# The order of the two down-projections and the last unit in a mixture-of-experts stage

## What was changed

On TensorE the first half's down-projection moves from behind the fourth unit to between the third and the fourth. On ScalarE the first half's three tiles of y are written ahead of the fourth gelu, the second half's two behind it.

```diff
+            def give(e0, h, dma0, half):
+
+                c0, c1 = HALF[half]
+                act.wait_ge(S["gate_ok"], e0 + (h + 1))
+                act.wait_ge(S["outB_done" if half else "outA_done"], e0 + (h + 1))
+                if half == 0 and later(e0):
+                    act.wait_ge(S[f"shared{h}"], dma0 * CH)
+                for c in range(c0, c1):
+                    last_y = nc.scalar.activation(y[:, h, c, :], bank[6 + half][:, (c - c0) * D:(c - c0 + 1) * D],
+                                                  ACT.Copy, scale=m_g[:, h, c:c + 1])
+                last_y.then_inc(S["y_ready"], 1)
+
             def expert(e0, h, units0, dma0, last=False):
                 for u in range(UNITS):
+                    if u == UNITS - 1:
+                        give(e0, h, dma0, 0)
                     half = u // FC
...
-                act.wait_ge(S["gate_ok"], e0 + (h + 1))
-                for half, (c0, c1) in enumerate(HALF):
-                    act.wait_ge(S["outB_done" if half else "outA_done"], e0 + (h + 1))
-                    if half == 0 and later(e0):
-                        act.wait_ge(S[f"shared{h}"], dma0 * CH)
-                    for c in range(c0, c1):
-                        last_y = nc.scalar.activation(y[:, h, c, :], bank[6 + half][:, (c - c0) * D:(c - c0 + 1) * D],
-                                                      ACT.Copy, scale=m_g[:, h, c:c + 1])
-                    last_y.then_inc(S["y_ready"], 1)
+                give(e0, h, dma0, 1)
...
                     unit(e, h, units0, dma0, 0, f)
                 if not last:
                     turn_window(e0 + (h + 1), 1 - h, dma0 + (16 + 16 * h))
-                for f in range(FC):
-                    unit(e, h, units0, dma0, 1, f)
-                for half in range(2):
-                    down(e, h, units0, dma0, half)
+                unit(e, h, units0, dma0, 1, 0)
+                down(e, h, units0, dma0, 0)
+                unit(e, h, units0, dma0, 1, 1)
+                down(e, h, units0, dma0, 1)
```

## What the kernel has to compute

```
logits = xf @ Wg;  top_vals, top_idx = top_k(softmax(logits), 2)
inp  = rows of each expert, at most 640 of 128 values
hid  = einsum('ech,ehf->ecf', inp, W_in)          # 128 -> 512
a, g = split(hid, 2)
hid  = gelu(a) * g                                # 256
out_e = einsum('ecf,efh->ech', hid, W_out)        # 256 -> 128
y    = sum over a token's two experts of out_e * gate
x    = x + tanh(g_ffn) * y
```

## Where the time went without the edit

| | |
|---|---|
| median of 3 runs | 254.25 us (254.07 to 257.88) |
| span of the profiled execution | 256.3 us |
| busy: PE, DVE, POOL, ACT | 175.8, 179.0, 146.2, 126.3 us |
| POOL L474, sends of `shares`, 35 | 34.7 us, 991 ns each |
| PE L944, down-projection, 160 | 20.3 us, 279 ns each |
| ACT L655, y, 40 | 12.0 us, 366 ns each |
| stretch of the experts | about 180 to 243 us |

### Its profile

One profiled execution on the slowest core, in us unless ns is written; L12 is line 12 of the kernel. 1 busy time (PEld: TensorE's weight loads), 2 busy tenths in 40 slices (PEclk: granted clock), 3 DMA queues, 4 the chain that ended last, 5 costly groups with the idle time before them and its releaser, 6 DMA issues.

```text
span 256.3 us, 4199 instructions
## 1 busy us (share of the span) xinstructions
PE 175.8 (69%) x1091; PEld 155.2 (61%) x1091; DVE 179.0 (70%) x656; ACT 126.3 (49%) x409; POOL 146.2 (57%) x149
## 2 busy tenths in 40 slices
PE   2764898998998989966877230002999999997000
PEld 1464777887887878855756220001998999986000
DVE  2889849999999999987768782000587788783264
ACT  4265175778786779652734405002465566664000
POOL 4564992186565776641287878750037777777600
PEclk9999799999999999979555555555699999999555
DMA  6999500000000000000011011113044544511778
GB/s 188 229 393 397 201 1 0 3 0 1 1 4 0 0 0 0 0 0 0 12 46 54 33 56 54 44 54 109 0 136 154 157 158 154 150 44 41 239 216 239
DMA packets 23186, 22.86 MB, mean 89 GB/s; under 512 B 2729, under 2 KB 17413, under 8 KB 23169
## 3 DMA queue, kind: packets, MB, share of 16 engines
q1 hardware_dynamic: 16629, 16.24, 19.9%
q0 software_dynamic: 2304, 4.33, 5.2%
q10 hardware_dynamic: 4236, 2.10, 3.0%
HBM read 11.36 MB, written 11.83 MB: 90 GB/s over the span
## 4 chain that ended last, share of the span: by engine, by line
PE 37%; issue 15%; DVE 14%; POOL 13%; DMA 10%; ACT 8%; POOLq 1%; DVEq 1%; SPq 0%; ACTq 0%
POOL windows L453 9%; PE bank L775 6%; PE bank L776 5%; PE bank L777 5%; PE bank L944 5%; PE bank L735 4%; ACT probs L532 3%; DVE rhn L1097 2%; DMA shares<-y,idx 2%; PE bank L745 2%; DMA late<-y,idx 2%; DMA late_in<-late 2%; POOL shares L474 2%; PE bank L761 2%; DMA x_tok<-in_x_dram 2%
## 5 line engine op out<-in xcount | busy, mean ns | idle before, releaser
L474 POOL DMA_INDIRECT shares<-y,idx x35 | 34.7, 991 | 29.9 <-ACT y L655 21.3
L453 POOL DMA_INDIRECT windows<-rows_sb,dest x32 | 33.0, 1031 | 14.5 <-issue 14.5
L775 PE MATMUL bank<-winT_hi,w_in_hi 128*128 128x384 f32 (+1 forms) x64 | 22.6, 353 | 3.0 <-DVE winT_lo L1385 1.9
L917 PE MATMUL bank<-ident,win 128*128 128x128 f32 x40 | 6.3, 292 | 24.6 <-DMA win<-windows 24.6
L532 ACT ACTIVATE probs<-bank,nmax,rstd_c 77x128 f32<-77x128 f32 x48 | 21.3, 449 | 1.8 <-DVE nmax L1065 1.8
L776 PE MATMUL bank<-winT_lo,w_in_hi 128*128 128x384 f32 (+1 forms) x64 | 20.4, 319 | 0.0
L777 PE MATMUL bank<-winT_hi,w_in_lo 128*128 128x384 f32 (+1 forms) x64 | 20.3, 317 | 0.0
L944 PE MATMUL bank<-wout_w,hid 128*128 128x128 f32 x160 | 20.3, 279 | 0.0
L917 PEld LDWEIGHTS bank<-ident,win 128*128 128x128 f32 x40 | 5.2, 151 | 24.9 <-DMA win<-windows 24.7
L1402 DVE TENSOR_TENSOR hid<-act_a,bank 128x384 f32<-128x384 f32 (+1 forms) x32 | 15.3, 485 | 7.0 <-ACT act_a L642 6.9
L642 ACT ACTIVATE act_a<-bank 128x384 f32<-128x384 f32 (+1 forms) x32 | 14.0, 437 | 12.6 <-PE bank L777 11.9
(11 more groups left out here) (183 smaller groups left out, 586.7 us busy)
## 6 DMA issues: line engine op xcount, KB each, us to landing
windows<-zeros SPq DMA_DIRECT2D x8, 340.0 KB, 6.3
win<-windows SPq DMA_DIRECT2D x8, 340.0 KB, 3.0
win_w<-in_L_ffn_W_in_dram SPq DMA_DIRECT2D x8, 256.0 KB
shares<-zeros SPq DMA_DIRECT2D x8, 256.0 KB, 4.6
x_tok<-in_x_dram ACTq DMA_DIRECT2D x4, 256.0 KB, 4.8
wout_w<-in_L_ffn_W_out_dram SPq DMA_DIRECT2D x8, 128.0 KB, 2.6
late<-zeros SPq DMA_DIRECT2D x4, 256.0 KB, 4.7
slots<-shares SPq DMA_DIRECT2D x4, 256.0 KB, 4.4
```

The source lines that it names most:

```text
L453: pool.indirect_dma_start(windows, bass.IndirectOffsetOnAxis(dest[:, b, k:k + 1], 0), rows_sb[:, b, :], None, bounds_check=E * WIN - 1, oo ...
L474: pool.indirect_dma_start(rows_to, bass.IndirectOffsetOnAxis(idx[:, e % 2, c:c + 1], 0), y[:, e % 2, c, :], None, bounds_check=last_row, o ...
L775: nc.tensor.matmul(out, w_hi, x_hi, start=start, stop=False)
```

## A guess before measuring

The prediction took TensorE's period to set the expert stage, with GpSimd having little room. From 254.25 us, it added 9.4 us for seven experts and took off 0.8 us in the last: 263.0 us, range 260.0 to 266.0.

## On the chip

Change in run time: +2.4%.

With the change the kernel takes 261.52 us (median of 4 runs, 259.94 to 264.17); before, in the same comparison, 255.15 us (254.07 to 257.88). The ratio is 1.0235 with a 95% interval of 1.0147 to 1.0324.

A forecast was written before the change was run, and what follows sets the result against it.

The forecast's parts named there:

- TensorE works without a gap and sets the period, and GpSimd has little room: Expert stage: TensorE's period sets the pace; GpSimd's five scatters begin every 6.68 us, idling only about half a microsecond.
- The strongest way to end not slower: Expert stage: GpSimd's scatters really set the period and hide the pause, giving 253.5 us; no chance of its own given.
- TensorE will stand idle for 1.35 us in each expert: End of each expert: second down-projection waits for last gelu and product, from near 206.85 to 208.97, about 1.35 us idle.
- Seven experts make 9.4 us: Expert stage: seven experts ahead of the last each add 1.35 us of idle TensorE, 9.4 us on the path.
- two periods of 7.0 us: Expert stage: two longer periods at loop turns might be absorbed, shorter by up to 0.8 us; not counted.
- The last expert gives back 0.8 us: Last expert: first outputs come earlier by the unit's 0.81 us and five scatters follow back to back, 0.8 us back.
- The granted clock might fall: TensorE in the expert stage: the clock might fall as TensorE pauses, making the time longer; not counted, no size given.

## Review

### Why the prediction was right, and where its sizes missed

The main cause is a wait that was hidden before and is open now. Before, TensorE did the first half's down-projection (1.36 us) while ScalarE and VectorE made the gelu and the product of the last unit. The change puts that work ahead of the unit, and nothing is left to run while the second half's down-projection waits for the product. In the trace of after TensorE stands still for 1.20 to 1.29 us in each expert, and an expert takes 7.83 us instead of 6.78. With the same order but a second down-projection that needn't wait for the last product an expert took 6.66 us, and the time was 256.15 us against 256.9 of before (ratio 0.9986, 0.9918 to 1.0053). With only one of the three tiles moved ahead of the unit, and ScalarE's order as before, an expert took 6.85 us in the profiled execution; its four runs, 256.03 to 260.47 us, leave more open (ratio 1.0041, 0.9937 to 1.0145).

The forecast was 263.0 us, 260.0 to 266.0, and slower by over 2% with a chance of 0.93; 261.52 us was measured, and the interval of the ratio, 1.0147 to 1.0324, doesn't settle the 2%. Step by step:

- *TensorE works without a gap and sets the period, and GpSimd has little room*: right in the main. GpSimd's idle time ahead of an expert's first scatter rose from 0.5 to 1.3 us, which it couldn't if GpSimd had set the pace. Of the 0.5 us the prediction took as room, 0.30 us stands ahead of every scatter, so the room was 0.2 us. The strongest way to end not slower, that GpSimd's scatters set the period, is ruled out for this change; but they are close behind, as in the run without the wait GpSimd sent without a pause in most experts, at 6.66 us per expert. TensorE did have gaps, two in seven experts, which the third step below comes to. The Trainium skill, "TensorE: Matmul & The Clock Gate", Part 2, says that matmuls stay in program order and only weight loads are pulled ahead. The traces agree: in the one of after the next expert's first matmul begins at 208.38, behind the eight of the down-projection that waited until 207.47.
- *TensorE will stand idle for 1.35 us in each expert*: the mechanism was right, the size somewhat too large; 1.20 to 1.29 us was measured, 1.23 in the mean. The mis-sized term is how far the gelu begins behind the last unit's end: 0.50 us was forecast, 0.30 to 0.39 measured. The prediction gave the three y 1.1 us, though three fifths of its own 1.60 us are 0.96; they took 0.88. Against that, they began 0.3 to 0.4 us behind the first down-projection and not 0.2, and the gelu began some 0.1 us ahead of the recorded end of the third y. The hand-overs from gelu to product and from product to matmul, put at next to nothing, took 0.03 and 0.06 us. So ScalarE's order holds the gelu up by 0.1 to 0.2 us, not 0.3: with only TensorE's order changed the wait was 1.09 us and the period 7.68 us, 0.15 less than with both.
- *Seven experts make 9.4 us*: 7.39 us was measured, and two parts are missing. The seven waits are 8.64 us together, which is the first, 0.8 us. The rest, about 1.25 us, is waiting that the kernel before already had, and that the longer period absorbs. The prediction had seen its two periods of 7.0 us, called them turns of a loop and left them out of the sum as something that might be absorbed. The absorbing was right, the name wrong: in the trace of before VectorE waits for the landing of the scatters of the expert two before, since they read the `idx` that it wants to write (5.9 us of waiting in six experts), and twice this reaches TensorE, for 0.81 and 0.57 us in its steps. After the change it reaches it nowhere. 8.64 - 1.38 is 7.26 us; the 0.13 us that is left is not told apart.
- *The last expert gives back 0.8 us*: 1.0 us came back, but it is not the same 0.8 us, and that the two are close is in part luck. From the start of the third unit's last matmul to the first scatter, the first expert took 3.45 us after and 4.35 before, 0.90 less, and the last 3.76 and 4.41, 0.65 less: that is y being out earlier, as forecast. Of it -0.52 us shows between the last scatter into `windows` and the first scatter of y, because the first expert's first two units ran 0.4 us longer after the change: TensorE's granted clock was at its lower level there (0.50, 1.2 GHz) in both kernels and rose later after the change. The other -0.48 us, from the last expert's first scatter to the end, the prediction had not seen. It lies in the loads and DMAs of the end; the loads of `shares` began 0.1 us ahead of that scatter after the change, and 0.6 us behind it before. That this is its cause was not tried.
- *The granted clock might fall*: it didn't after the change (1.00 from 180 to 240 us, with waits of 1.2 to 1.3 us). It did once in the run with only ScalarE's order changed, whose waits are 1.8 us by the profile's count.

Sum: 7.39 - 0.52 - 0.48 = 6.39 us in the profiled executions, and 6.37 us between the medians. The rise that was forecast is 8.6 us, so it was too large by a third. The time missed by only 1.5 us because the kernel before came out 0.9 us above the 254.25 us that the forecast started from, which is chance.

### What to carry to other kernels

Where an engine works through its instructions in the order of the program, as TensorE does here, work that needs nothing from the newest result is worth most right behind the instruction that starts a chain on other engines. Moved ahead of it, it leaves the wait for the chain's end open, even though no operation was added. To price such a move, add up the chain (here gelu 0.39, product 0.42, and 0.3 to 0.4 us of hand-overs) and subtract what is left behind the instruction, then look at which waits of the old kernel the longer period swallows. Moving ScalarE's order without that of TensorE, which feeds it, cost most of all, 5.4%; moving TensorE's alone cost in the expert stage as much as moving both.

### What the runs showed of the hardware

A scatter that GpSimd began while VectorE made `w_in_lo` took longer: 1.33 to 1.41 us after the change, when the first scatter of seven experts began 0.12 to 0.20 us behind the start of `w_in_lo`, against 0.97 us as a rule. After, one pair of them:

```profile
183.79 0.68 DVE L1396 TENSOR_TENSOR w_in_lo<-win_w,w_in_hi 128x512 fp32r<-128x512 f32 x1
...
183.99 1.33 POOL L474 DMA_INDIRECT shares<-y,idx  x1 [17.25 <-ACT y L642]
```

With TensorE's order alone, where the scatter at 214.29 begins after `w_in_lo` has ended, it took 0.97 us. `w_in_lo` reads two tensors from SBUF. The earlier the scatter began within it, the longer it took: 1.49 us when begun 0.04 us behind the start of `w_in_lo` (200.96, before), 1.40 us at 0.13, 1.33 us at 0.20, 1.14 us at 0.39 (205.66, in the run whose second down-projection doesn't wait) and 1.04 us at 0.49 (208.00, before). Begun 0.02 us ahead of it (227.90, before), a scatter took 0.97 us. Begun 0.21 us into `winT_lo`, which is as long but reads one of its two inputs from `bank`, in PSUM, it took 0.97 us too (212.99, after). The Trainium skill, "GPSIMD Engine Reference", Specifications, says that GpSimd shares its SBUF interfaces with VectorE and meets contention when a VectorE instruction has two SBUF inputs; the traces agree for scatters that begin inside such an instruction, up to 0.52 us longer, and show none for one that began ahead of it. It is not what made the change slower: with TensorE's order alone no scatter of `shares` took over 0.98 us, and the period was 7.68 us all the same.

In the run with only ScalarE's order changed the granted clock fell for one stretch in the middle of the experts. Its view by stretches (us; busy us and number on PE, PEld, DVE, ACT, POOL; granted clock, DMA share, GB/s), and four matmuls of the same shape, with a step of 0.32 us to the next ahead of the recovery and of 0.17 us behind it. Figures between 0.50 and 1.00 are means over a stretch with both of the clock's levels in it; from 207 to 208 us it was 0.50, the lower, 1.2 GHz:

```profile
196.00:204.00 8.00, 6.76 (x49) 6.44 (x49) 5.45 (x26) 3.79 (x11) 5.29 (x5) 1.00 0.36 101
204.00:208.00 4.00, 2.45 (x12) 2.45 (x13) 2.59 (x17) 1.67 (x6) 2.15 (x2) 0.78 0.43 145
208.00:212.50 4.50, 4.50 (x28) 4.34 (x28) 2.05 (x8) 2.52 (x6) 3.13 (x4) 0.81 0.23 67
...
207.00:208.00 1.00, 1.00 (x5) 1.00 (x4) 0.69 (x6) 0.63 (x2) 0.75 (x1) 0.50 0.18 53
```

```profile
209.05 0.52 PE L782 MATMUL bank<-winT_lo,w_in_hi 128*128 128x384 f32 x1
209.37 0.48 PE L783 MATMUL bank<-winT_hi,w_in_lo 128*128 128x384 f32 x1
209.69 0.34 PE L781 MATMUL bank<-winT_hi,w_in_hi 128*128 128x384 f32 x1
209.86 0.34 PE L782 MATMUL bank<-winT_lo,w_in_hi 128*128 128x384 f32 x1
```

TensorE had just stood idle for 1.84 us, ending at 205.55, and the lower level shows from 206 us on (0.63 from 206 to 207 us). One period became 10.06 us instead of 8.5. The other experts of that run have such a pause too, 1.75 to 1.84 us, and kept the full clock; why this one didn't is open.
